# Order of the row scatters on GpSimd and of a register load on VectorE in a gated cross-attention and routed FFN kernel

### What is the reference?

```python
x = x + tanh(g_xattn[0]) * xattn(layernorm(x), ctx, ctx, mask, wq, bq, wk, bk, wv, bv, wo, bo)
h = layernorm(x)
top1 = argmax(softmax(h @ router_w + router_b))            # one of E = 8 experts per token
for i in range(E):
    a, g = split(h @ w1[i] + b1[i])                        # 128 -> 2 x 512
    y = (a * sigmoid(g)) @ w2[i] + b2[i]                   # 512 -> 128
    out = out + where(top1 == i, y, 0)
x = x + tanh(g_ffn[0]) * out
```

### What does the change do?

Three edits. (1) In the POOL loop `rstd_2(14)` (B - 2) leaves step 15 and comes behind the last of the 22 scatters, so tile 21's scatter follows tile 20's. (2) In steps below 12 at most two scatters are made in place of three: tiles 0 to 11 go two a step in steps 6 to 11. (3) On DVE the register load of the expert number leaves `weights` and becomes `expert`; in the FFN loop it is made right behind `finish(t)`, ahead of the table piece, for the copy of the next iteration.

```diff
             for i in range(1, B):
-                rstd_2(i - 1)
+                if i < B - 1:
+                    rstd_2(i - 1)
                 for n, (b0, b_end) in enumerate(GROUPS):
                     if place_at[n] == i and n <= EARLY:
                         ready = b_end * TB
-                room = 3
+                room = 2 if i < B - 4 else 3
                 while sent < ready and room:
                     scatter(sent)
...
             while sent < ready:
                 scatter(sent)
                 sent += 1
+            rstd_2(B - 2)
...
-            def weights(t):
+            def expert(t):
+
+                return dve.value_load(tile_expert[0:1, t:t + 1], min_val=0, max_val=E - 1)
+
+            def weights(t, e):
 
                 k = t % 2
                 f0 = F if t < T1 else 0
-                e = dve.value_load(tile_expert[0:1, t:t + 1], min_val=0, max_val=E - 1)
                 need(dve, a_psum2, t - 1)
                 dve.tensor_copy(w_1s[:, k, f0:], w_1[:, bass.ds(e, 1), f0:].rearrange("p o f -> p (o f)"))\
                     .then_inc(w1_ready, 1)
...
-            weights(0)
-            weights(1)
+            weights(0, expert(0))
+            weights(1, expert(1))
...
             gate(0)
+            coming = expert(2)
             for t in range(FT):
                 if t == 0:
                     add_residual(B - 1)
                     statistics2(B - 1)
                     moments2(B - 1)
                 if t + 2 < FT:
-                    weights(t + 2)
+                    weights(t + 2, coming)
                 if t + 1 < FT:
                     gate(t + 1)
                 finish(t)
+                if t + 3 < FT:
+                    coming = expert(t + 3)
                 if t == 2:
                     tiles_taken()
```

### What did one profiled run look like?

How to read it: one execution, slowest core, us unless ns; L and a number is a source line. 1 busy time by engine, 2 the same in 40 slices (tenths; PEclk the granted TensorE clock), 3 DMA queues, 4 the chain that set the end, 5 groups by cost and what they waited for, 6 DMA issues and landing times.

```text
span 304.0 us, 8450 instructions
## 1 busy us (share of the span) xinstructions
PE 247.4 (81%) x2454; PEld 185.9 (61%) x2454; DVE 223.3 (73%) x622; ACT 146.9 (48%) x403; POOL 141.6 (47%) x225
## 2 busy tenths in 40 slices
PE   2577557889998989999985099987999999999960
PEld 2155212445554545555453099886999999999950
DVE  7877545789899989999997137777777777777740
ACT  1579821454454445554546077654554455445410
POOL 3363020055551871643652247548654565555440
PEclk9999995999999999999999579999999999999995
DMA  7999900000000110110111155026344222200000
GB/s 193 234 337 354 306 4 0 2 0 3 3 2 2 53 56 2 56 56 15 61 53 39 53 151 147 27 80 190 110 134 116 75 54 67 64 29 10 28 7 0
DMA packets 22380, 24.14 MB, mean 79 GB/s; under 512 B 3695, under 2 KB 19506, under 8 KB 22208
## 3 DMA queue, kind: packets, MB, share of 16 engines
q1 hardware_dynamic: 18848, 17.05, 19.8%
q0 software_dynamic: 2784, 6.43, 6.0%
q10 hardware_dynamic: 704, 0.13, 0.2%
HBM read 16.23 MB, written 8.91 MB: 83 GB/s over the span
## 4 chain that ended last, share of the span: by engine, by line
PE 66%; DVE 13%; issue 8%; ACT 4%; POOL 4%; DMA 2%; SPq 1%; DVEq 0%; POOLq 0%; ACTq 0%
PE ps_A L1252 12%; PE ps_B L1252 11%; PE ps_Y L1267 6%; PE ps_O L1267 6%; PE ps_O L1131 6%; PE ps_B L1100 3%; DVE sb_inv L777 3%; PE ps_A L1043 3%; PE ps_A L1077 3%; DVE sb_top L784 2%; PE ps_Y L1142 2%; PE ps_B L1161 2%; ACT sb_pT L553 2%; PE ps_B L1109 2%; PE ps_A L1082 2%
## 5 line engine op out<-in xcount | busy, mean ns | idle before, releaser
L447 POOL DMA_INDIRECT out_dram<-sb_early,sb_k x39 | 40.8, 1047 | 40.3 <-DVE sb_early L964 37.3
L784 DVE TENSOR_REDUCE sb_top<-ps_A 128x16 f32<-128x1024 f32 x32 | 39.0, 1218 | 7.5 <-PE ps_A L1082 6.8
L1252 PE MATMUL ps_A<-sb_early 128*128 128x128 f32 x320 | 40.5, 281 | 1.6 <-issue 1.5
L390 POOL DMA_INDIRECT routed_rows<-sb_xr,sb_pos x32 | 32.6, 1020 | 15.6 <-issue 7.8
L1252 PEld LDWEIGHTS ps_A<-sb_early 128*128 128x128 f32 x320 | 38.7, 198 | 1.9 <-issue 1.9
L1252 PE MATMUL ps_B<-sb_early 128*128 128x128 f32 x304 | 37.4, 276 | 1.6 <-issue 1.5
L553 ACT ACTIVATE sb_pT<-ps_B 128x512 f32<-128x512 f32 x64 | 33.0, 603 | 8.8 <-PE ps_B L1118 8.8
L1252 PEld LDWEIGHTS ps_B<-sb_early 128*128 128x128 f32 x304 | 35.4, 192 | 2.2 <-issue 2.1
L953 DVE SCALAR_TENSOR_TENSOR sb_qT<-ps_A,sb_b1T,sb_qT 128x128 f32<-128x128 f32 x80 | 22.6, 344 | 18.4 <-PE ps_A L1252 10.2
L616 ACT ACTIVATE sb_qT<-ps_A,sb_b1T 128x128 f32<-128x128 f32 x80 | 22.9, 367 | 25.1 <-PE ps_A L1252 24.5
L942 DVE COPY sb_early<-sb_w 128x1024 f32 (+1 forms) x39 | 24.1, 619 | 14.5 <-issue 11.5
(11 more groups left out here) (167 smaller groups left out, 459.0 us busy)
## 6 DMA issues: line engine op xcount, KB each, us to landing
sb_k<-routed_rows SPq DMA_DIRECT2D x39, 132.0 KB, 2.2
sb_w<-in_L_ffn_w_dram SPq DMA_DIRECT2D x4, 1024.0 KB, 11.2
sb_xr<-in_x_dram SPq DMA_DIRECT2D x4, 512.0 KB, 6.7
sb_w<-in_L_ffn_w_dram SPq DMA_DIRECT2D x4, 512.0 KB, 10.1
routed_rows<-routed_rows SPq DMA_DIRECT2D x8, 132.0 KB
routed_rows<-sb_pad_rows SPq DMA_DIRECT2D x7, 132.0 KB, 4.7
out_dram<-sb_early,sb_k POOLq DMA_INDIRECT x39, 2.5
sb_ctx_sb<-in_ctx_dram SPq DMA_DIRECT2D x1, 512.0 KB, 4.5
```

The costliest lines, as they stand in the source:

```text
L390: pool.indirect_dma_start(routed[:, :], bass.IndirectOffsetOnAxis(ap=pos[:, t:t + 1], axis=0), xr[:, t, :], None, bounds_check=ROWS - 1, o ...
L447: pool.indirect_dma_start(out_rows, bass.IndirectOffsetOnAxis(ap=fr[:, k, 2 * D:2 * D + 1].bitcast(I32), axis=0), fo[:, k, :], None, bound ...
L784: dve.tensor_reduce(top[:, b % 2, t, :], psA[:, :].rearrange("p (h k) -> p h k", k=C), AX.X, ALU.max).then_inc(a_max, 1)
L1252: last = pe.matmul((up_bank, gate_bank)[c](k)[:, f * P:(f + 1) * P], w_1s[:, k, o:o + P], fxT[:, k, :], start=True, stop=True)
```

### How fast was the old version?

| | us |
|---|---|
| median of 3 runs | 307.75 |
| the runs | 305.17, 307.75, 308.04 |
| the profiled execution | 305.72 |
| its span (first to last instruction) | 304.0 |

### What was predicted before the run?

PE bounds the end alone (214 to 292 us); savings lie in its earlier waits. Terms 7.5 + 1.3 + 1.2 + 2.4 = 12.4 us, from 306.6 to 294; range 291 to 298.5.

### Faster or slower?

Run time went down by 3.8%.

The changed kernel takes 295.37 us (median of 4 runs, 294.54 to 295.71) where the kernel before took 306.98 beside it (305.17 to 308.04): a ratio of 0.9624, 95% interval 0.9568 to 0.9679. The profiled execution took 294.54 us, with a span of 292.8 us against 304.0, so 11.2 us of span went.

| stretch | before | after | gained |
|---|---|---|---|
| first attention step, `subtract_maxima(0)` starts at | 51.92 | 51.02 | 0.90 (not the change, see below) |
| step 6, from the 8th to the 9th `subtract_maxima` | 8.14 | 6.85 | 1.29 |
| tile 20's scatter to the start of `up(0)` | 15.84 | 8.72 | 7.12 |
| start of `up(0)` to start of `up(1)` | 3.61 | 3.93 | -0.32 |
| start of `up(1)` to the end of the span | 125.2 | 123.0 | 2.2 |

A forecast was written before the change was run, and what follows sets the result against it.

The forecast's parts named there:

- Edit 1, 7.5 forecast: Turn to the FFN: tile 21's scatter starts 7.49 us earlier, PE's first transpose comes at 166.46; 7.5 us gained.
- rival of a scatter held up by DVE's small operations: First table, until 162.32: POOL can't make the scatter's descriptors, starts 1.7 later; 5.8 for edit 1, 296 us; chance 0.07.
- The clock, 1.3 forecast: First `up` at the turn to the FFN: shorter pause keeps PE's clock full, 1.3 us gained; ends 0 and 1.3.
- the clock falls all the same: Rival at `up(0)`: PE's clock falls despite the shorter pause, so no 1.3 us gain; 295.5 us, chance 0.20.
- the first pause in the earlier trace rows: PE's pause at 42 to 46 us: 0.09 us of work between 42 and 44, clock fell in 44 to 46.
- Edit 2, 1.2 forecast: Attention step 6: a scatter fewer ahead of L428, so `norm2(6)` and `shifts(8)` come earlier; 1.2 us, ends 0 and 1.27.
- The row with the warning: Step 6: DVE's L812 took 1.25 us, not 0.18, ending with POOL's L428; moved L428 would be just clear.
- Edit 3, 2.4 forecast: FFN table steps: load hidden ahead of tables, `up` stalls of 1.06, 1.53, 0.40 shrink; 2.4 us, ends 0.3 and 3.0.
- the row without idle time: FFN on DVE: a load costs no idle time where the sequencer makes it while DVE works through `gate`.
- sign "under 0.5": Sign for edit 3 in the FFN: `up` stalls under 0.5 us, with L942 directly behind the table pieces.
- The loss side: Iterations 2, 4 and 5: load moves ahead of pieces PE hardly waits for; nothing, or 0.41 us each lost.
- The reference point: Whole run: the forecast was set on the three runs' middle, 306.6 us, 0.9 above the profiled execution.

The follow-up runs named there:

- the second timing: The changed kernel with its code unchanged, timed again against the kernel before on another chip: 296.29 us, ratio 0.9676.
- edit 1 alone: Kernel before with only tile 21's scatter moved ahead of `rstd_2(14)`; three scatters a step and the late load kept: 299.06 us, ratio 0.9817.
- edit 2 alone: Kernel before with only the limit of two scatters a step in steps 6 to 11: 304.55 us, ratio 0.9973.

### Why was the prediction right, and where its steps were off?

The direction, the size and the order of the terms held: 294 was forecast, 295.37 measured, within the range; 12.4 us was the sum, 11.2 us went from the span, 0.90 of them by the clock's moment and not by the change. Between these two traces the change is worth 10.3, 2.1 less than the sum: 1.6 of that is the clock, 0.4 edit 1, 0.2 edit 3, and edit 2 gave 0.1 more. With 10.3 the forecast would have been 296.3, which is what the second timing gave; that the first came as near to 294 as 295.37 is in part luck.

**Edit 1, 7.5 forecast, 7.1 measured.** The scatter moved as worked out: 1.28 us behind tile 20's, and the first row's transpose came 7.58 us earlier against that scatter (14.61 to 7.03). What was not worked out is that `up(0)` stands behind the second row too. Its transfer took 2.52 us and `turn(1)` waited 1.18 us more; 0.46 us was lost there. What made this transfer longer than the 2.02 us that it took before was not tried. The rival of a scatter held up by DVE's small operations was wrong here: the scatter took 0.97 us.

**The clock, 1.3 forecast, -0.3 measured: the step that failed.** The first `up` of before did not run wholly at the low clock, as the prediction has it: its last 0.5 us were at 1.00 again. The rival "the clock falls all the same" came true in both profiles of the changed kernel and in that of edit 1 alone. The forecast had `up(0)` start at 167.69 and the fall near 167.8, and took a start ahead of the fall for safe, though an `up` of 2 us can't be over in 0.1; the first pause in the earlier trace rows spoke against it already. Here the fall came at 165.9, while PE had done nothing but two transposes since 162.13. And the price was read too high: that `up(0)` loses 1.3 us does not make it 1.3 at the end. With the fall filled away, and the second row out of the way, the end moved by 0.8 us, since DVE's copy for `up(2)` is the next bound. The step priced the wait and didn't ask what is late next.

**Edit 2, 1.2 forecast, 1.29 measured.** As worked out. The row with the warning was read rightly as well: L814 now lies clear of the bias scaling and takes 0.18 us. By the rule of the Trainium skill that was named beside it ("SBUF — State Buffer", section "SBUF: two separate sides") it should, and the trace agrees.

**Edit 3, 2.4 forecast, 2.2 measured, 1.4 of it shown to be the edit's.** The load is hidden ahead of the pieces in iterations 6 to 8, as the row without idle time had it. The stalls are 0.26, 0.87 and none against about 0.3, 0.5 and none forecast; the sign "under 0.5" failed at the second. The 2.2 has luck in it: 0.5 us of it is a delay in the profile of before that the runs of edit 1 and edit 2 alone don't have either. The loss side was seen, and its price (nothing, or 0.41 each) held: the pieces of iterations 2, 4 and 5 start 0.29, 0.16 and 0.38 us behind `finish`. What was not foreseen is that the one-hot operation in front of the ranks then takes 0.23 us more as well. A kernel that keeps the load behind the pieces there is 0.3 us shorter from `up(3)` to the end, in two traces.

**The reference point.** The terms were taken from 306.6, between the profiled execution and the median, and the after median is 0.8 above its profiled execution: the same spread, which the runs above trace to the clock's falls where they have a profile.

### What carries over to other kernels?

Ahead of moving an instruction in a queue that is worked off in order, ask what its own inputs are and what the instruction ahead of it waits for: here a scatter with old inputs stood 7.5 us behind a wait that wasn't its own, and two lines brought back 7.1. Price a stall that is removed by what is late next, not by its length: 2.5 us at the second `up` was 0.8 at the end, and moving that next bound only brought up the one behind it, one `up` later. And read what an edit is worth against more than one profile of the kernel without it: edit 3 was 1.9 us against one and 1.4 against two others. Where PE rests and then works loosely, it can pay to fill the rest with matmuls that nobody reads before comparing small changes: with both rests filled and the first `up` ahead of the second turn, the medians of three kernels lay 2.2 to 3.7 us below the changed kernel on the same chip, and their six runs spread over 1.5, 3.2 and 1.5 us in place of 4.2.

### What did the runs show that was not expected?

The clock's fall belongs to a place in the code only in part. Two falls are regular. One lies ahead of the first attention step in each of the ten profiles without fillers there, but anywhere from 44.5 to 47.1 us. The other lies between the last attention step and the end of the first `up`, in each profile without fillers there. Three more are there in some executions and not in others of the same code: near 53.7 in the second step (which cost 1.7 us), near 96.3 in the eighth (1.6 us) and near 160.5 to 161 in the last, in three profiles (1.7 us in one). What PE did before is the same kind of thing each time: it waited for another engine between short pieces of work (0.12 us of work from 42 to 44 us, a wait of 0.55 us for ACT ahead of 53.7, one of 1.20 us for DVE at 93, waits of 0.48 and 0.64 us ahead of 160.5). It did so in the executions without a fall too. The fillers stand in two other rests than these last three, and yet none of the three shows in the profiles of the three kernels with both. That doesn't say that they are gone: other runs of these kernels, without a trace, have mean granted clocks down to 0.968, where the profile without any of these falls has 0.987.
